# Attention with 16 heads: second copies of the values one unit later, one slot's maximum rows on SyncE, a head's weighted values moved between two groups of transposes

**Trace summary.** How to read it: one execution, slowest core, us unless ns; L and a number is a source line. 1 busy time by engine, 2 the same in 40 slices (tenths; PEclk the granted TensorE clock), 3 DMA queues, 4 the chain that set the end, 5 groups by cost and what they waited for, 6 DMA issues and landing times. The chain is left out here.

```text
span 1477.9 us, 30364 instructions
## 1 busy us (share of the span) xinstructions
PE 1429.5 (97%) x12048; PEld 1283.2 (87%) x12048; DVE 1110.2 (75%) x1955; ACT 812.0 (55%) x1468; POOL 448.5 (30%) x450
## 2 busy tenths in 40 slices
PE   7999999999999999998899999989999999999998
PEld 4578888887878888876799999989999999999998
DVE  4688787877778787778776666897766667788887
ACT  3266766666676666676555555565334333454331
POOL 2276665766676666666100000000000000000000
PEclk9999999999999999999899999999999999999999
DMA  8634444444444344465344444545755556599884
GB/s 276 157 90 101 118 107 102 126 94 106 98 119 102 98 96 97 102 164 152 116 150 152 161 168 176 201 157 185 265 202 197 208 211 244 196 316 300 302 298 179
DMA packets 126893, 247.15 MB, mean 167 GB/s; under 512 B 13976, under 2 KB 36504, under 8 KB 126752
## 3 DMA queue, kind: packets, MB, share of 16 engines
q1 hardware_dynamic: 122720, 241.56, 52.3%
q10 hardware_dynamic: 4032, 3.66, 0.8%
HBM read 114.58 MB, written 79.72 MB: 131 GB/s over the span
## 5 line engine op out<-in xcount | busy, mean ns | idle before, releaser
L568 POOL TENSOR_TENSOR prob_lo<-prob,prob_hi 128x512 f16<-128x512 f32 x256 | 302.9, 1186 | 151.2 <-ACT prob L701 150.3
L694 ACT ACTIVATE prob_hi<-key_score 128x512 f16<-128x512 f32 x320 | 191.0, 597 | 132.0 <-PE key_score L1035 130.6
L2506 PE MATMUL sum_b<-op,w 128*128 128x256 f32 x1728 | 218.0, 284 | 1.8 <-DVE op L2004 1.3
L922 PE MATMUL lin<-h_parts,wqk 128*128 128x512 f32 x768 | 214.8, 402 | 3.7 <-POOL h_parts L528 2.8
L2506 PEld LDWEIGHTS sum_b<-op,w 128*128 128x128 f32 x1728 | 211.4, 192 | 2.9 <-DVE op L2004 1.5
L876 DVE TENSOR_REDUCE row_max<-score 128x1 f32<-128x512 f32 (+2 forms) x384 | 180.0, 497 | 21.5 <-PE score L1022 21.2
L701 ACT ACTIVATE prob<-key_score 128x512 f32<-128x512 f32 x320 | 190.4, 595 | 0.0
L922 PEld LDWEIGHTS lin<-h_parts,wqk 128*128 128x128 f32 x768 | 139.8, 191 | 32.9 <-DVE h_parts L749 4.7
L1022 PE MATMUL score<-stack 96*128 96x512 f32 (+3 forms) x512 | 154.6, 363 | 0.0
L2506 PE MATMUL sum_e<-op,w 128*128 128x256 f32 x1152 | 146.7, 284 | 3.0 <-issue 1.4
L1035 PE MATMUL key_score<-stack 98*128 98x512 f32 (+3 forms) x512 | 143.3, 341 | 3.7 <-DMA stack<-max_rows 3.7
(11 more groups left out here) (166 smaller groups left out, 2592.1 us busy)
## 6 DMA issues: line engine op xcount, KB each, us to landing
stack<-qk_parts SPq DMA_DIRECT2D x384, 128.0 KB, 2.4
late_op_whole<-y_dram SPq DMA_DIRECT2D x40, 512.0 KB, 5.2
y_dram<-u_c SPq DMA_DIRECT2D x32, 512.0 KB, 3.1
blk<-y_dram SPq DMA_DIRECT2D x32, 512.0 KB, 4.2
y_dram<-y_sum SPq DMA_DIRECT2D x24, 512.0 KB, 3.1
x_tiles<-x SPq DMA_DIRECT2D x32, 256.0 KB, 3.3
attn_dram<-o_rows SPq DMA_DIRECT2D x32, 256.0 KB, 2.3
x_dram<-res_tiles SPq DMA_DIRECT2D x8, 1024.0 KB, 8.6
```

Source lines behind the costliest of these rows:

```text
L568: nc.gpsimd.tensor_tensor(prob_lo[:, key[1] % 2, u, :], prob[:, u, :], prob_hi[:, key[1] % 2, u, :], ALU.subtract).then_inc(lo_pool, 1)
L694: nc.scalar.activation(prob_hi[:, q % 2, u, :], bank[:], ACT.Exp, scale=SOFTMAX_SCALE, bias=P_SHIFT)
L922: mm = nc.tensor.matmul(lin_bank_of((QK, f))[:], wqk[:, wl, c, at:at + P], h[:, hl, c, :], start=(c == 0 and k == 0), stop=(c == NC_ - 1 a ...
L2506: mm = nc.tensor.matmul(dst, w[:, wl, c, cols], data[:, dl, c, :], start=begin, stop=end, skip_group_check=again)
```

**Timings so far.**

- median of 3 runs: 1477.23 us (1475.37 to 1480.91)
- profiled execution's own time: 1479.69 us
- its span: 1477.9 us
- PE busy: 1429.5 us, 97% of the span
- DVE, ACT, POOL busy: 1110.2, 812.0, 448.5 us
- stretch 310 to 380 us (inside attention): PE 68.29, DVE 54.31, ACT 48.24, POOL 45.64 us busy
- granted TensorE clock, mean: 0.993

**Computes.**

```python
h = layernorm(x) * (1 + ca) + sa
q, k, v = split(h @ W_attn.T)            # 16 heads, d = 32
att = softmax(causal(q @ k.T) / sqrt(d))
x = x + ga * ((att @ v) @ W_proj.T)
h = layernorm(x) * (1 + cb) + sb
x = x + gb * mlp(h)                      # 512 -> 1024 -> 1024 -> 512, two relus
```

**Patch.** ScalarE's second copy of a value item (the rest, into the third part of `v`) is issued in the unit after the item, behind that unit's two exponentials, and no longer right behind the first copy. The negated maximum rows are sent by SyncE in the slot p = 4 of every batch, as they were in some slots of the last batch; ScalarE sent them before. In the unit with two TURN items TensorE makes the second head's weighted values between them and not behind both.

```diff
     def rows_on_sync(b, p):
-        return b == B - 1 and NEXT_FROM < p <= PAIRS
+        return p == NEXT_FROM or b == B - 1 and NEXT_FROM < p <= PAIRS
...
+    def work_before(b, p, u, more):
+        if u:
+            return work(b, p, u - 1, more)
+        if p:
+            return work(b, p - 1, UNITS - 1, more)
+        if b:
+            return work(b - 1, PAIRS - 1, UNITS - 1, True)
+        return [(0, item) for item in before_first()]
...
# SyncE
-                    if u == 2 and not first and rows_on_sync(b, p):
+                    if u == 2 and rows_on_sync(b, p):
...
# ScalarE
                 nc.scalar.copy(v[:, t, hs, D:2 * D], heads(lin_bank_of((V, g, t))[:, 0:C // 2])).then_inc(lin_act, 1)
+
+            def v_middle_parts(n, g, t):
+                hs = slice(g * H // 2, (g + 1) * H // 2)
+                rest = full[:, ORDER.index((V, g, t)) % 2, 0:C // 2].rearrange("p (h d) -> p h d", d=D)
                 act.wait_ge(lin_taken, LIN_CREDITS + lin_no(n, (V, g, t)) + 1)
-                nc.scalar.copy(v[:, t, hs, 2 * D:3 * D], heads(full[:, ORDER.index((V, g, t)) % 2, 0:C // 2]))\
-                    .then_inc(v_mid_ready, 1)
+                nc.scalar.copy(v[:, t, hs, 2 * D:3 * D], rest).then_inc(v_mid_ready, 1)
...
                         nc.scalar.activation(prob[:, u, :], bank[:], ACT.Exp, scale=SOFTMAX_SCALE, bias=P_SHIFT)\
                             .then_inc(prob_ready, 1)
+                    for n, item in work_before(b, p, u, more):
+                        if item[0] == V and last_item(item):
+                            v_middle_parts(n, item[1], item[2])
...
# TensorE
-                    for n, item in work(b, p, u, more):
+                    weighted = behind(b, p, 3, first)
+                    items = work(b, p, u, more)
+                    turns = [item for n, item in items if item[0] == TURN]
+                    for n, item in items:
+                        if weighted and u == 3 and len(turns) == 2 and item == turns[1]:
+                            weighted_values(*weighted, 1)
                         do_item(n, item)
-                    weighted = behind(b, p, 3, first)
-                    if weighted and u in (1, 3):
+                    if weighted and (u == 1 or u == 3 and len(turns) < 2):
                         weighted_values(*weighted, u // 2)
```

**Effect.** About level: a run takes 0.26% less time than it did.

The changed kernel took 1476.3 us (median of 20 runs, 1473.38 to 1478.77) and the kernel before, timed beside it, 1480.12 us (20 runs). The ratio is 0.9974, 95% interval 0.9967 to 0.9981: 3.8 us faster. The profiled execution has a span of 1475.9 us (1477.9 before), PE 1432.4, DVE 1107.5, ACT 811.9 and POOL 449.3 us busy. The instructions of each engine are the same in number (12048 on PE in both); what changed is waiting.

What follows compares the result with a forecast made beforehand. The prediction took TensorE to bound attention, with the next batch's first query projection held by a chain on other engines. A gain of 7 x 0.35 = 2.5 us gave 1474.7 us, range 1469 to 1479.

Steps and rivals of the forecast that it cites:

- The path that set the time was the forecast one: Fifth slot: next batch's first query projection waits for a chain without TensorE work, begun by ScalarE's first modulation.
- TensorE's hole: TensorE's wait before the third transposed group, about 1.7 us a batch; moved weighted values fill it, most reopens a unit later.
- The rival: Third group's wait: filled hole stays filled, at most 7 x 1.7 = 12 us, 1465 us; chance 0.11 for over 0.5% faster.
- the issues of the maximum rows hold ScalarE: Fifth slot: first modulation starts just after the second issue ends (335.82 us); with rows on SyncE it waits for exponentials only.
- The copy in front of the modulation: Fifth slot, ScalarE: moved copy of 0.41 us precedes the first modulation, which still starts near 335.6, 0.35 us earlier.
- Elsewhere ScalarE and GpSimd have slack, and the later copies should cost TensorE nothing: Outside the fifth slot's chain: slack on ScalarE and GpSimd, so the later copies cost TensorE nothing; no gain counted.
- a batch gains only what the first modulation gains: Chain to the next batch's first query projection: each link starts as its forerunner ends, so a batch gains 0.35 us.
- The factor of seven: Seven batches prepare a next one, each counted with the same gain in its fifth slot: 7 x 0.35 = 2.5 us.

**Why the prediction was right, and what it mis-sized.**

**The time.** I forecast 1474.7 us from 1477.23, a gain of 2.5 us; the kernel gained 3.8 us (ratio 0.9974), 1476.3 from 1480.12. The time lay within 0.5% of the kernel before, as forecast, and in the range of 1469 to 1479 us. The path that set the time was the forecast one, but a whole term was missing from the sum, and its two factors, the number of slots and the step of each, were off in opposite directions.

**The main cause.** The gain is that ScalarE starts the first modulation for the next batch sooner in the fifth slot, plus some 0.2 us a batch that the later copies win in the second slot. In the batch near 330 us the first modulation moved from 1.88 to 1.47 us after the first transposed group, and the next batch's first query projection from 6.62 to 6.23 us; the batch went from 79.64 to 79.04 us. In the same batch of all seven kernels the modulation started between 1.18 and 1.89 us and the projection 4.74 to 4.83 us behind it. From the second fifth slot's first transposed group to the seventh's (174.48 to 574.54 us before, 176.95 to 572.24 after) it took 4.8 us less. Of these, 1.5 us belong to a fall of the clock that the trace before has there and the trace after has not, so 3.3 us are left for five batches. The last fifth slot adds 0.39 us behind them. The first one moved the projection 0.10 us the other way; its batch cannot be compared, as the clock was low for longer in it after the change, but with the weighted values put back it took 81.81 us against 81.95 before. Together that is 3.5 to 3.8 us, against 3.8 measured (interval 2.8 to 4.9).

**That TensorE's hole is not the cost.** I said that the weighted values would fill the 1.7 us hole and that most of it would open again a unit later. They filled less: with that move alone the hole before the third group went from 1.71 to 0.98 us, and one of 0.29 us opened before the fourth. What followed for the time was right. With that move alone the batch stayed at 79.65 us (79.64 before), and with that move taken out of the changed kernel the batch was 79.06 us (79.04 with it). TensorE got 0.73 us ahead for one unit and had lost it two units later, as the projection's bank is freed by a chain over ScalarE, VectorE and GpSimd that holds none of its work. The rival, that the filled hole stays filled for up to 12 us, is refuted.

**That the issues of the maximum rows hold ScalarE.** I took it from the second issue's end at 335.82 us and the modulation's start at 335.95. Right: with only these two issues moved to SyncE, the modulation started 0.62 us earlier, directly behind the exponential, and the batch took 79.09 us. In this batch that single line gives nearly all that the whole change gives. The Trainium skill, "DMA: Bandwidth & Descriptors", section "Issuing engines are not separate DMA queues", says that starting DMAs from several engines saves only the sequencer's time to start them. The trace agrees: an issue took 0.63 us, there are two in the slot, and the modulation started 0.13 us behind the end of the second.

**The copy in front of the modulation.** I charged the moved copy (0.41 us) against the chain and put the modulation 0.35 us earlier in all. The terms as I gave them, 335.4 - 0.1 + 0.41 = 335.7, come to only 0.24 us earlier. It came 0.41 us earlier, as ScalarE starts an instruction some 0.1 us before the row of the one before it ends (copy 336.31 + 0.42 = 336.73, modulation 336.61). The charge itself was real: with that one copy put behind the modulation, the modulation started at 1.18 and not 1.47 us, the projection at 6.01 and not 6.23, and the batch took 78.80 us.

**The step that failed.** "Elsewhere ScalarE and GpSimd have slack, and the later copies should cost TensorE nothing", and with it "a batch gains only what the first modulation gains". The copies cost TensorE nothing in the second slot, but I gave them no gain there. In the batch near 330 us they win 0.20 us, where TensorE waited for VectorE to read a score bank (VectorE's read ended at 380.16, TensorE went on at 380.22). VectorE works there almost without a break behind a value item that waited for ScalarE. ScalarE comes to that item sooner when no second copy, with its own wait of 0.56 us, stands ahead: VectorE's wait was 1.13 us before and 0.73 after. With the copies alone the batch was 79.17 us: 0.25 us from the fifth slot and 0.20 from the second. In five batches the masks of the unit behind this wait came 0.16 to 0.30 us sooner after the projection ahead of them, 1.1 us in all; in the last batch TensorE did not wait there before either. My sum had nothing for this.

**The factor of seven.** I counted seven equal fifth slots. Five of them moved the modulation by 0.41 or 0.42 us and the third only by 0.15, as it started at 1.62 us already before the change. In the first one the modulation came 0.35 us later (2.87 against 2.52 us), because it waits for GpSimd's subtraction of a value item, which now starts behind the later copy. So there the copies did cost something: the projection came at 9.07 and not 8.97 us. The projections of the seven fifth slots moved by 0.41, 0.14 and four times 0.39 us, less 0.10 in the first, which is 2.0 us and not 2.5. That this lies so near the forecast is in part luck, as too many slots were multiplied by too small a step.

**What stays open.** The parts do not add up in the timed ratios (0.9984, 0.9967 and 0.9965 alone, 0.9974 together). The batches explain why the last two do not add: together the copy stands between the exponentials and the modulation and takes back 0.21 us of what the rows gave, and what the copies alone won in the fifth slot (0.25 us) came from an earlier start of issues that are no longer there. They explain little of the 0.9984 of the weighted values alone: this move gained 0.4 us in the first of the seven fifth slots and nothing in the others. Its runs had a higher mean granted clock than those of the kernel before (0.9928 against 0.9916), and at equal clock 0.8 to 2.2 us of the 2.4 are left. Taken out of the whole change, the same move changed the median by 0.01 us. Some 0.4 us of the 3.3 us in five batches lie in neither slot's wait; one wait of TensorE of 0.33 us for maximum rows to land is among them, and no run isolates it.

**What to carry to other kernels.**

A hole in the timeline of the engine that bounds the kernel is the cost only if nothing else reaches its next dependence later: follow the chain on the other engines from the hole to the next item that needs their result, and price the change by how far it moves the chain's first link. Moving the bounding engine's own work into the hole gains nothing while that chain ends last. Look at what an engine's instruction stream does between a result's arrival and the chain's next link (issues of DMAs, copies that others need later) and put it behind the link or on another engine; a copy moved out of one engine's way can land in front of another critical link. And before one slot's gain is multiplied by the number of slots, look at each of them in the trace: the first and the third of seven gained less here.

**What the runs showed of the hardware.**

An issue of a small DMA (4 KB, 0.63 us of the ScalarE queue) let the activation in front of it go on running, but the next activation started only 0.13 us after the second issue's end: it costs ScalarE no busy time and shows in its row as idle time, which the profile put down to TensorE (0.52 us "<-PE lin L912", a group that had ended 1.3 us before).

A standstill of TensorE of 1.72 us was once followed by some 3 us at the 1.2 GHz level, and cost that slot 8.14 - 6.62 = 1.5 us, as much as two and a half batches gain by the change; five other holes of 1.46 to 1.73 us in the same trace were followed by none. Why it fell there stays open.

The mean granted clock of one and the same kernel differed between runs from 0.988 to 0.994, and its span with it, from 1480.9 us (mean of three runs at 0.988) to 1475.6 us (mean of five at 0.994). That is more than the whole gain of this change, so single batches of the traces with a granted clock of 1.00 show it more sharply than medians do.
